# Order of VectorE's work in one step of an edge sum: add to the slab, then make the next one-hot and spread

### What is the reference?

```python
# layer 0: 6250 nodes, 200000 edges
h = silu(edge_scalars @ fcW1 / sqrt(RAD))
w = h @ fcW2 / sqrt(HID)
wA, wB, wC, wD = w[:, :64], w[:, 64:128], w[:, 128:160], w[:, 160:192]
xs, xv = f_s[edge_src], f_v[edge_src]
y0, y1 = edge_attr[:, :1], edge_attr[:, 1:4]
outA = wA * xs * y0
outD = wD * einsum('eud,ed->eu', xv, y1) * INV3
outB = wB[:, :, None] * xs[:, :, None] * y1[:, None, :]
outC = wC[:, :, None] * xv * y0[:, :, None]
agg = segment_sum(concatenate([outA, outD, outB, outC]), edge_dst)
# then linear maps by node, a rotation, a layer norm
# layer 1: the same gather and segment_sum, with no weights w
m_agg = segment_sum(m, dst)
x = layernorm(x + (x + relu(linear(m_agg))))
```

### What does the change do?

In the step for chunk `c`, VectorE made the one-hot and the spread of chunk `c + 1` before it added chunk `c` to the slab. Now it adds first and makes them afterwards. This holds for both layers. Nothing else is changed.

```diff
@@ -850,8 +850,9 @@
                 if not is_last(c, 1):
                     if weighted:
                         weigh(c + 1, i, h + 1)
+                sum_windows(c, h)
+                if not is_last(c, 1):
                     first_spread(c + 1, h + 1)
-                sum_windows(c, h)
                 if weighted and h == 0 and not is_last(c, RING):
```

### What did one profiled run look like?

How to read it: one execution, slowest core, us unless ns; L and a number is a source line. 1 busy time by engine, 2 the same in 40 slices (tenths; PEclk the granted TensorE clock), 3 DMA queues, 4 the chain that set the end, 5 groups by cost and what they waited for, 6 DMA issues and landing times. The chain is left out here.

```text
span 4240.9 us, 60276 instructions
## 1 busy us (share of the span) xinstructions
PE 2672.4 (63%) x11254; PEld 2081.8 (49%) x11367; DVE 1899.9 (45%) x4943; ACT 311.1 (7%) x777; POOL 2972.0 (70%) x3136
## 2 busy tenths in 40 slices
PE   8677777777777777777762554454545445555554
PEld 4455545555555555554542444444444444444444
DVE  3565656666666666666663222222222222222222
ACT  2000000000000000000021000000000000000000
POOL 0776767777777777777625777777777777777775
PEclk9888888989988889888875666666666666666666
DMA  5665545444444445445423333333333333333333
GB/s 165 183 180 161 158 133 132 129 126 130 134 126 129 134 129 132 129 125 133 120 69 85 95 95 92 96 96 92 95 92 96 97 94 96 92 95 96 91 97 82
DMA packets 440365, 491.28 MB, mean 116 GB/s; under 512 B 140032, under 2 KB 360768, under 8 KB 440064
## 3 DMA queue, kind: packets, MB, share of 16 engines
q0 software_dynamic: 150672, 260.45, 25.7%
q1 hardware_dynamic: 164240, 136.26, 10.5%
q10 hardware_dynamic: 125408, 94.14, 7.3%
HBM read 376.19 MB, written 114.37 MB: 116 GB/s over the span
## 5 line engine op out<-in xcount | busy, mean ns | idle before, releaser
L486 POOL DMA_INDIRECT gathered<-src_table,edge_src x1563 | 1485.6, 950 | 615.9 <-issue 461.0
L486 POOL DMA_INDIRECT gathered<-x_table,edge_src x1563 | 1482.8, 949 | 584.5 <-issue 475.8
L593 PE MATMUL window<-gathered,spread 128*128 128x160 f32 x3150 | 869.7, 464 | 1026.7 <-DMA gathered<-x_table,edge_src 982.6
L593 PE MATMUL window<-product,spread 128*128 128x320 f32 x3150 | 1093.0, 508 | 432.5 <-DVE slab L804 414.1
L593 PEld LDWEIGHTS window<-gathered,spread 128*128 128x128 f32 x3150 | 791.8, 318 | 1095.9 <-issue 968.5
L593 PEld LDWEIGHTS window<-product,spread 128*128 128x128 f32 x3150 | 695.5, 226 | 742.0 <-issue 568.0
L798 DVE TENSOR_TENSOR slab<-window,slab 128x160 f32<-128x160 f32 x225 | 73.1, 325 | 1267.2 <-PE window L593 1260.6
L766 DVE TENSOR_TENSOR product<-w_banks,gathered 128x192 f32<-128x192 f32 x1568 | 490.0, 348 | 0.0
L578 PE MATMUL w_banks<-fc,hidden 64*128 64x192 f32 x3136 | 381.0, 346 | 72.9 <-DVE spread L783 50.4
L761 DVE TENSOR_TENSOR product<-w_banks,gathered 128x256 f32<-128x256 f32 (+1 forms) x896 | 343.8, 384 | 91.6 <-issue 50.9
L578 PEld LDWEIGHTS w_banks<-fc,hidden 64*128 64x128 f32 x3136 | 285.2, 187 | 154.6 <-DVE spread L783 95.2
(11 more groups left out here) (108 smaller groups left out, 735.8 us busy)
## 6 DMA issues: line engine op xcount, KB each, us to landing
slab<-total SPq DMA_DIRECT2D x452, 80.0 KB
total<-slab SPq DMA_DIRECT2D x450, 80.0 KB
sums<-total SPq DMA_DIRECT2D x98, 320.0 KB, 3.3
radial<-radial_parts ACTq DMA_DIRECT2D x224, 128.0 KB
radial_parts<-parts ACTq DMA_DIRECT2D x165, 168.0 KB
gathered<-src_table,edge_src POOLq DMA_INDIRECT x1563
gathered<-x_table,edge_src POOLq DMA_INDIRECT x1563, 2.6
total<-zeros ACTq DMA_DIRECT2D x55, 320.0 KB
```

The costliest lines, as they stand in the source:

```text
L486: pool.indirect_dma_start(gathered[0:rows, h, k, :], None, table, bass.IndirectOffsetOnAxis(keep["src"][0:rows, t:t + 1], axis=0),).then_i ...
L593: mm = pe.matmul(window[:, 0:width], spread[:, h % 2, k, :], product[:, h % 2, k, :] if weighted else gathered[:, h, k, :], start=(k == 0) ...
```

### What were the times without the change?

| what | value |
|---|---|
| median of 3 runs | 4247.49 us (4242.5 to 4259.44) |
| the profiled execution's own time | 4243.03 us |
| its span | 4240.9 us |
| GpSimd busy | 2972.0 us (70%) |
| TensorE (matmul) busy | 2672.4 us (63%) |
| VectorE busy | 1899.9 us (45%) |
| ScalarE busy | 311.1 us (7%) |
| one-hot of layer 0 (L779), mean of one | 461 ns |
| `spread` of layer 0 (L783), mean of one | 1092 ns |
| each of the two adds of layer 0 (L801, L804), mean of one | 384 ns |
| add of layer 1 (L798), mean of one | 325 ns |

### What did the forecast say?

Layer 1 was taken as bound by GpSimd's gathers, layer 0 by the slab's round trip. 3.2 + 0.6 = 3.8 us a loop step, 210 us over 56, less a third is 135 us: 4380 us, between 4290 and 4465.

### Did it help?

Change in run time: +1.2%.

The changed kernel takes 4295.46 us (median of 4 runs, 4294.8 to 4296.48), the kernel before 4244.99 us beside it (4 runs): a ratio of 1.0118, 95% interval 1.0085 to 1.0151. It is 50 us slower. The forecast of slower holds, and the time lies in the lower part of the stated range; but the forecast loss, 135 us, was 2.7 times too large.

A forecast was written before the change was run, and what follows sets the result against it.

The forecast's parts named there:

- The forecast of slower: Whole kernel: slower by over 0.5%, chance 0.80; within 0.5% had 0.14 and faster by over 0.5% had 0.06.
- the forecast loss, 135 us: Layer 0: 3.8 us a loop step, 210 us over 56, less a third.
- Layer 1 is filled by the gathers: Layer 1: GpSimd's gathers fill the stage, a chunk leaves 8.7 us, so the new order costs nothing.
- The length of the new chain from add to add: Layer 0, TensorE: one-hot and spread 2.05, half of weights and hidden product 1.1, products 4.03, add 0.84: 8.0 us.
- The shortest step: Layer 0: the shortest of the other steps goes from about 7.5 us to 8.1, adding 0.6 us a loop step.
- The clock: Layer 0: products may meet a higher clock behind the weights; one of two reasons for taking off a third.
- 8 us becomes 8 + 2.05 + 1.1 = 11.2 us: Layer 0, once in four chunks, at the 320 KB load of sums: add to add grows 3.2 us, or more.
- where the slab's round trip is longer that is hidden: Layer 0: a slab round trip longer than TensorE's 8.0 us chain hides it; otherwise the loop pays.
- a third: Layer 0: taken off the 210 us for less crowding by gathers and a possibly higher clock, leaving 135 us.
- GpSimd's gathers crowding the slab's transfers less: Layer 0: the gathers then crowd the slab's transfers less; one of two reasons for taking off a third.

### Why was the prediction right on the side and wrong on the size?

**The main cause.** A loop step of layer 0 has four chunks, and so four adds to the slab. In the changed kernel TensorE's seven products start 3.1 to 3.5 us behind an add (medians of the four kinds of steps) where they started 0.14 us behind it (0.67 us behind the second add), because the next spread, and behind it half of the weights, now come after the add. The products then end last before most adds: from 200 to 2000 us VectorE waited for them 347.6 us in 143 cases, for 3.2 us in 4 cases before. The step from a loop step's first add to its second grew from 8.23 to 9.82 us and that from the third to the fourth from 7.70 to 8.42 us, together 2.31 us, 129 us over 56 loop steps. The two other steps shrank by 1.59 us, 89 us. The balance, 40 us, is most of the 46.8 us by which layer 0 grew in the two traces; the kernel took 50 us more (1.2%). With one product of seven left out the first of these steps fell to 9.27 us in the changed order and stayed, at 8.29 us, as long as it was in the old one: there TensorE sets the end only in the changed order.

**What was right.**
- Layer 1 is filled by the gathers, and what it paid can't be told from nothing: with the change in layer 0 alone the kernel took 4285.87 us, a ratio of 1.0103 (1.0080 to 1.0127) against 1.0118 (1.0085 to 1.0151) for the whole change.
- Layer 0's loss goes by TensorE's chain and not by GpSimd's slots, which also come free later: with the slots freed ahead of the add the kernel still took 4279.52 us, 38 us more than the kernel before beside it.
- The length of the new chain from add to add (spread, half of the weights, products, add), forecast at 8.0 us: from the second to the third add the changed kernel takes 7.92 us and from the third to the fourth 7.96 us (medians).
- The shortest step was forecast to go from 7.5 to 8.1 us; it went from 7.70 to 8.42 us (means).
- The clock: the products were expected to meet a higher one behind the weights, and did (below).

**What failed: the term "8 us becomes 8 + 2.05 + 1.1 = 11.2 us".** This is the step behind the 320 KB load of sums, from a loop step's first add to its second, where TensorE has idled and its products run slowly. The forecast put the whole delay of the products on top of the 8 us. The step became 9.82 us: it grew by 1.59 us and not by 3.2, and that alone is 90 us over 56 loop steps. The start of the products did move by 3.4 us (0.14 to 3.51 us, medians), but two parts of that did not reach the add. First, the old step had room: the products ended 0.7 us before the add (median), because VectorE's own work (split, weights' products, one-hot and spread) ended only 7.25 us behind the last add. An added delay has to use up such room first. The forecast had read one loop step in which there was none: its products took 7.09 us, where the mean of 46 is 6.27 us. In the timeline of before, from 998 to 1007 us:

```profile
998.64 7.09 PE L593 MATMUL window<-product,spread 128*128 128x320 f32 x14 [6.29 <-DVE slab L804]
```

Second, the products got faster, from 6.5 to 5.6 us (medians): they met a higher clock. In the loop step above the granted clock was 0.51 of full speed, near the lower of its two levels, 1.2 GHz, after TensorE had idled 6.3 us; in the same kind of step of the kernel after it was 0.72, after TensorE had idled 2.5 us and then made half of the weights. The windows of before, 999 to 1005 us, and of after, 1028.4 to 1034 us (each in a fence of its own; columns: length, busy us and instructions of TensorE, its weight load, VectorE, ScalarE and GpSimd, granted clock, DMA share, GB/s):

```profile
999.00:1005.00 6.00, 6.00 (x12) 3.75 (x12) 5.34 (x18) 0.60 (x1) 3.27 (x4) 0.51 0.56 140
```

```profile
1028.40:1034.00 5.60, 5.26 (x17) 3.75 (x18) 3.71 (x13) 0.60 (x1) 4.08 (x6) 0.72 0.54 137
```

Over 46 such steps the clock during the products was 0.64 before and 0.74 after. The weights and the shorter idle time changed together, so these rows don't say which of them raised it. By medians the step should grow by 3.4 - 0.9 - 0.7 = 1.8 us, by means by 3.48 - 0.90 - 0.94 = 1.64 us, near the 1.59 us measured. The Trainium skill, "TensorE: Matmul & The Clock Gate", section "What's actually happening", says that the array's default is the throttled clock and that activity releases it; the windows agree. When the weights were taken out of the chain, so that TensorE idled up to the products again (5.3 us), these took 6.4 us at a clock of 0.64, and the kernel got slower (4309.41 us): what the earlier start gave, the lower clock and the slab took back.

**What failed: "where the slab's round trip is longer that is hidden", taken as no change.** Two of the four steps were left out of the sum, as ones in which the slab's store and load hide the longer chain. They got shorter, by 0.85 us (second to third add) and 0.74 us (fourth to next first). Over 56 loop steps that is 89 us. The forecast took a third, 75 us, off its loss of 210 us for such effects, so this side of the sum was near by size, and by luck: it named two causes. The first, GpSimd's gathers crowding the slab's transfers less, is not borne out: with the slots of gathered rows freed for GpSimd earlier both steps were a little shorter, 8.34 and 10.53 us. The second, the clock, is in the paragraph above and is part of the 1.59 us. What shortened the fourth to next first step was not seen. In the kernel before, ScalarE issues 320 KB of zeros ahead of the slab's store, or within 0.2 us behind it, in 25 of 46 loop steps. The step from the fourth add to the next first then took 12.15 us, and 10.67 us in the other 21. In the changed kernel the zeros always come 4.2 us or more behind the store. With the old order kept and the zeros alone held until the add, the step fell from 11.40 to 10.64 us, and the kernel to 4213.88 us, 27 us less than the 4240.91 us of before beside it. The change took the step to 10.66 us; that the two agree so well is chance, for in the changed order the store was followed by the next transfer after 2.4 us (median) and the products ended last in 37% of these steps, while with the zeros held it took 5.5 us in most loop steps. So part of the loss was probably paid back because the change moved a transfer that it doesn't mention; that the zeros are also the reason in the changed order is inferred from their place there, not isolated.

**What stays open.** Why the second to third step is 0.85 us shorter in the changed order. It is so in every run with the weights behind the spread (8.34 to 8.66 us) and in none without (9.21 to 10.53 us). In 78% of these steps of the changed kernel the products end last, so the slab's load landed earlier still. A delay of all of ScalarE's transfers in the old order didn't bring it about: it left the step at 9.60 us, and with one more microsecond at 10.53 us. Also open is why six products of seven saved the old order 63 us and the changed one 40 us. Most of the 63 us goes with the step from the fourth add to the next first, where the zeros then stood ahead of the store in only 10 of 46 loop steps.

### What carries over to other kernels?

Before moving work behind the last wait of a loop, follow who is released by it: here VectorE's own work between two adds was unchanged, and the cost arose on TensorE, whose products started at once before and now had a chain of 3 us in front. When sizing such a delay, subtract the room that the follower had (the idle time between its end and the next event) as a mean over many steps and not from one, and take its duration in the new place, not in the old. Where a serial store and load of one tile sets the loop, look where the other queues' large transfers stand against it in each loop step, since their place shifts with any change of order and can pay or cost as much as the change itself.

### What was not expected of the hardware?

A transfer on ScalarE's queue holds up a store on SyncE's: with 320 KB of zeros issued 0.57 us ahead, the next transfer behind an 80 KB store, which waits for it to land, was issued 7.1 us after it, and 2.0 us after it with the zeros 1.1 us behind. Holding back the zeros alone made the kernel 27 us faster (4213.88 us for 4240.91). The Trainium skill, "DMA: Bandwidth & Descriptors", section "Issuing engines are not separate DMA queues", says that transfers of all issuing engines run on the same 16 DMA engines and interleave. The rows agree that they share. They also show that a microsecond in the time of issue decides how long the store takes: with the zeros 0.14 us behind it the next transfer still came 5.5 us after it (median), some 3.5 us late. The DMA engines were busy only 51% of the time from 130 to 2100 us, so the mean share tells nothing of this.

The granted clock fell to 0.51 in the products behind an idle time of 6.3 us, and was 1.00 from 1008 to 1011.8 us, in the same work of the next chunk: 7.1 us and 3.9 us for seven products.
